# Regrouping the shared-expert units, the softmax exponential and the combines of a fused attention and mixture-of-experts kernel

## Chip, cores and metric

The kernel runs on one core of a Trainium2 chip. The metric is device time in microseconds (us) for one execution, as the median of several. All data is float32 unless said otherwise.

## The reference

The input x is 64 sequences of 128 tokens with 128 features; ctx is 64 sequences of 77 tokens with 96 features. Two gated residual blocks follow each other:

```python
# block 1: cross attention, 16 heads of 8 features
attn = softmax(clip(q @ k.T * 8 ** -0.5, -1e4, 1e4))       # q from layernorm(x), k and v from ctx
x = x + tanh(g_xattn) * ((attn @ v) @ Wo + bo)
# block 2: mixture of 32 experts, 4 per token, and a shared expert
flat = layernorm(x)                                        # 8192 tokens x 128
scores = softmax(flat @ router_w.T + router_bias)
w4, idx4 = top_k(scores, 4); w4 = w4 / w4.sum()
h = silu(flat @ gate_w[e].T) * (flat @ up_w[e].T)          # e in idx4, 128 hidden features
out = sum over the 4 of w4 * (h @ down_w[e].T)
out = out + (silu(flat @ sgate_w.T) * (flat @ sup_w.T)) @ sdown_w.T     # 512 hidden features
x = x + tanh(g_ffn) * out
```

## The kernel before

Every engine has a program of its own, in a fixed order, and meets the others at counting semaphores; `need(engine, semaphore, count)` is a wait, `then_inc` a signal. An engine never goes past an instruction that waits. The kernel has three stages.

**Attention and routing.** A software pipeline (`pipeline`, `step`) takes one image (sequence) per step; in step i, different parts of the work of images i + 2 down to i - 3 stand side by side (`has(k)` says that image i + k exists; the part for image i - 3 is under `has(-3)`). The steps 4 to 59 run in a loop of four.

- TensorE: scores (L968), transpose of the normalised token rows for the router (L976, `x2T_p`), k and v (L958), transposes of the probabilities in three groups (`turn(0)` to `turn(2)`, L920 and L926), the logits matmul (L982, `lg_p`), transpose of xn (L987), which waits for VectorE's `kv_d`, then q, the output projection and the context products (`context`, L943 and L948).
- VectorE: maxima of the scores (L668), `kvbd` (L679: k and v spread to four heads under a mask, 128x616), the logits plus router bias (`lg`, L685), top 4, positions by expert, the difference of score and maximum (L713, into `prob`, 128x616 in each of two halves), the normalised row written four times as `payload` (L753), and the target rows `slot` (L764). `payload` waits until the scatters of the image two earlier have landed.
- ScalarE: Relu of the negated difference (`relu(n)`, L476, the first 256 columns of each of two groups, so 128x512), Relu of the remaining 52 columns of four groups into `ptail` (L481), Exp when the transposed probabilities are copied out of PSUM (`fill`, L488), copies of transposes, small Ln and Exp for the layer norms. The copies of the router's row transpose (L551 and L552, `x2T_d`, `x2Ta_d`) stand at the end of the step; the logits matmul waits for both.
- POOL (GpSimd): layer norm of the next image, positions times one-hot, and four scatters an image (L432) of payload rows to `x_rows` in DRAM, which is sorted by expert.

**Experts.** Sorted rows make 288 tiles of 128 rows, in 16 bodies of `U3` = 18 tiles. SyncE loads a tile (`xin`, L350) once the scatter that used its slot a body earlier has landed (`y_sent`). TensorE transposes it (L1067, two tiles ahead), multiplies gate and up (L1072), transposes h (L1077) and multiplies down (L1083, two tiles behind); ScalarE copies and does silu, VectorE multiplies gate by up (L839) and writes y (L845); POOL scatters the 128 rows of y to `y_rows` (L450).

The shared expert is cut into 64 units: 16 chunks of 4 images, 4 units (128 of the 512 hidden features) each. A unit is a gate product and an up product of 512 columns, a silu, a product on VectorE (`shared_hidden` or `mixed_hidden`), and a down product in four parts; after four units `take` or `mixed_take` adds the chunk to x. The first `EARLY` = 2 chunks are computed before the experts. `MID` = 8 chunks are mixed into the bodies: two bodies share a chunk, and the units stand at the tiles `UNIT_AT` = (6, 14) of each body (gate there, up one tile later, down three tiles later). Two bodies make one turn of the loop.

**Tail.** SyncE waits for all y scatters, loads y in 16 chunks of 1 MB into four buffers (L366) and stores each finished chunk (L371). TensorE computes the remaining 6 chunks (24 units, L1036 and L1045). VectorE does their products and, between them, `combine`: four adds of 128x512 (L886) of one loaded chunk. The order there is written out:

```python
for n in range(4 * late, B):
    shared_hidden(n, n % 4)
    if n % 4 == 0 and n > 4 * late:
        take(n // 4 - 1)
    if n >= 4 * late + 4 and ready < n // 4:
        combine(ready)
        ready += 1
take(CHUNKS - 1)
for c in range(ready, CHUNKS):
    combine(c)
```

Of the kernel before, what the change touches and what calls it, by code (L numbers as in the profile page):

```python
# [19 lines left out]
ALU = mybir.AluOpType  # L20
ACT = mybir.ActivationFunctionType
AX_X = mybir.AxisListType.X

B, T, D = 64, 128, 128
# [9 lines left out]
TOKENS = B * T  # L34
CHUNKS = B // 4
EARLY = 2
MID = 8
ROW = D + 2
STRIDE = TOKENS + 128
DUMMY = E * STRIDE  # L40
# [6 lines left out]
TW = EAT + U3 + 2  # L47
EHALF = 12
PER = 2
UNIT_AT = (6, 14)  # L50
PADS_SP = 20
NOWHERE = 1 << 20

# [17 lines left out]
def build(nc, x, ctxT, wkv, wts, vecs, consts, gu, dn, out):  # L71
# [4 lines left out]
    with ExitStack() as stack:  # L76
# [6 lines left out]
        def sems(name, n=2):  # L83
# [110 lines left out]

        ctx_in, sent = sems("ctx_in"), sems("sent")
        names = ("st1_d mv1_d lv1_d rs1_d xc_d xn_d xnT_p xnT_d kv_p kv_d q_p q_d vt_p vt_d s_p mx_d mxc_d diff_d relu_d "
                 "pt_p pt_d pv_p rden_d on_d oT_p oT_d y_p xb_d x1_d st2_d mv2_d lv2_d rs2_d x2_d x2T_p x2T_d x2Ta_d "
                 "lg_p lg_d top_d ntop_d idx_d idxf_d oh_d pre_p pos_d base_d prod_d slotf_d slot_d e4_d "
                 "rse_d gate_d pidx_d dest_d")
        S = {n: sem(n) for n in names.split()}  # L200
        (st1_d, mv1_d, lv1_d, rs1_d, xc_d, xn_d, xnT_p, xnT_d, kv_p, kv_d, q_p, q_d, vt_p, vt_d, s_p, mx_d, mxc_d, diff_d,
         relu_d, pt_p, pt_d, pv_p, rden_d, on_d, oT_p, oT_d, y_p, xb_d, x1_d, st2_d, mv2_d, lv2_d, rs2_d,
         x2_d, x2T_p, x2T_d, x2Ta_d, lg_p, lg_d, top_d, ntop_d, idx_d, idxf_d, oh_d, pre_p, pos_d, base_d, prod_d,
         slotf_d, slot_d, e4_d, rse_d, gate_d, pidx_d, dest_d) = S.values()

# [11 lines left out]
        def need(eng, s, count):  # L217

            if not isinstance(count, int) or count > 0:
                eng.wait_ge(s, count)  # L220
# [37 lines left out]
            count = n[u // len(places) + 2]  # L258
            return ins._wait_ge(places[u % len(places)], count)

        def bodies(body, fori):

            body(0, 0, 0, first=True)
            body(1, 0, 1)
            with fori(1, MID - 1) as c:
                body(2 * c, c, 0)
                body(2 * c + 1, c, 1)
            body(TG - 2, MID - 1, 0)
            body(TG - 1, MID - 1, 1, last=True)

        def numbers(eng, numbers_sb, at, n, top):

# [187 lines left out]
        def _(act):  # L460
# [8 lines left out]
            def step(i, u, has):  # L469
# [1 line left out]


                def relu(n):
                    p = prob[:, u, 2 * n:2 * n + 2, 0:128 * CH]
                    need(act, diff_d, 2 * i + n + 1)
                    nc.scalar.activation(p, p, ACT.Relu, scale=-1.0).then_inc(relu_d, 1)  # L476

                def relu_tails():
                    need(act, diff_d, 2 * i)
                    need(act, pt_p, FILLS * (i - 1))  # L480
                    nc.scalar.activation(ptail[:, o, :, 0:TAIL], prob[:, o, :, 128 * CH:GK], ACT.Relu,  # L481
                                         scale=-1.0).then_inc(relu_d, 1)

                def fill(f):
                    n = 4 if f < FILLS - 1 else NG // 2
                    need(act, pt_p, FILLS * (i - 1) + f + 1)
                    need(act, pv_p, FILLS * (i - 2) + f + 1)
                    nc.scalar.activation(pT[:, f, 0:n, :].rearrange("p a b -> p (a b)"), ps_p[:, 0:n * T], ACT.Exp,  # L488
                                         scale=-1.0).then_inc(pt_d, 1)

                if has(-1):
                    relu_tails()
                if has(2):
                    m = i + 2
                    need(act, mv1_d, m + 1)
# [40 lines left out]
                if has(1):  # L536
                    need(act, vt_p, i + 2)
                    need(act, pv_p, FILLS * i)
                    nc.scalar.copy(vt[:, o, :, :, 0:GH * HD],
                                   ps_f[:, 0:CH * D].rearrange("p (c g d) -> p c g d", c=CH, g=NG))  # L540
                    for m in range(2):
                        rows = slice(64 * m, 64 * m + TAIL)
                        r = nc.scalar.copy(vtail[rows, o, :, m, 0:GH * HD],
                                           ps_f[rows, CH * D:(CH + 1) * D].rearrange(
                                               "p (g m d) -> p g m d", m=2, d=GH * HD)[:, :, m, :])
                    r.then_inc(vt_d, 1)
                if has(-2):
# [42 lines left out]
            def body(j, c, half, first=False, last=False):  # L590
                n = counts(act, j, U3 // PER + 1)
                for u in range(U3):
                    silu(n, u)
                    if not (first and u == 0):
                        h_turned(n, u - 1)
                    if not (last and u >= U3 - 2):
                        evac(n, u + 2)
                    if u in UNIT_AT:
                        mixed_silu(c, 2 * half + UNIT_AT.index(u))

            for u in range(2):
                evac(counts(act, 0, 1), u)
            bodies(body, act.Fori)
            h_turned(counts(act, TG - 1, U3 // PER), U3 - 1)


# [5 lines left out]
        def _(dve):  # L612
# [25 lines left out]
            def step(i, u, has):  # L638
# [223 lines left out]
            def body(j, c, half, first=False, last=False):  # L862
                n = counts(dve, j, U3 // PER)
                for u in range(U3):
                    hidden(n, u)
                    if not (first and u < 2):
                        result(n, u - 2)
                    if u - 2 in UNIT_AT:
                        mixed_hidden(c, 2 * half + UNIT_AT.index(u - 2))
                if half:  # L870
                    mixed_take(c)

            bodies(body, dve.Fori)
            for u in range(2):
                result(counts(dve, TG), u - 2)

# [12 lines left out]
            ready = 0  # L889
            for n in range(4 * late, B):  # L890
                shared_hidden(n, n % 4)
                if n % 4 == 0 and n > 4 * late:
                    take(n // 4 - 1)
                if n >= 4 * late + 4 and ready < n // 4:
                    combine(ready)
                    ready += 1
            take(CHUNKS - 1)
            for c in range(ready, CHUNKS):
                combine(c)

        @block.tensor
        def _(pe):
# [7 lines left out]
            def step(i, u, has):  # L910
                o = 1 - u

                def turn(f):
                    m = i - 1
                    need(pe, relu_d, 3 * m + f + 1)
                    need(pe, pt_d, FILLS * m + f)
                    if f < FILLS - 1:
                        for n in range(4):
                            g, c = divmod(4 * f + n, CH)
                            r = nc.tensor.transpose(ps_p[:, n * T:(n + 1) * T], prob[:, o, g, 128 * c:128 * (c + 1)],  # L920
                                                    ident)
                    else:

                        for n in range(NG // 2):
                            two = ptail[:, o, 2 * n:2 * n + 2, :].rearrange("p m k -> p (m k)")
                            r = nc.tensor.transpose(ps_p[:, n * T:(n + 1) * T], two, ident)  # L926
                    r.then_inc(pt_p, 1)
# [185 lines left out]
            def body(j, c, half, first=False, last=False):  # L1113

                es = numbers(pe, tab_sb, j * TW + EAT, EHALF, E - 1)
                n, n16 = counts(pe, j, U3 // PER + 1), counts(pe, j, 2, dma=True)
                for u in range(U3):
                    gate_up(n, u, es[u + 2])
                    if u in UNIT_AT:
                        mixed_gate(c, 2 * half + UNIT_AT.index(u))  # L1120
                    if u - 1 in UNIT_AT:
                        mixed_up(c, 2 * half + UNIT_AT.index(u - 1))
# [6 lines left out]
                    if u - 3 in UNIT_AT:  # L1129
                        mixed_down(c, 2 * half + UNIT_AT.index(u - 3))  # L1130
# [7 lines left out]

            for u in range(2):
                turn_x(counts(pe, 0, 1, dma=True), counts(pe, 0, 1), u)  # L1140
            bodies(body, pe.Fori)


            for u in range(PER):
# [65 lines left out]
```

## Time and profile before

| | us |
|---|---|
| median of 3 runs | 1082.5 (1080.21 to 1084.99) |
| the profiled execution, its own time | 1080.21 |
| its span, first to last instruction | 1078.3 |
| TensorE matmul busy | 954.1 (88%) |
| VectorE busy | 736.7 (68%) |
| ScalarE busy | 613.7 (57%) |
| GpSimd (POOL) busy | 682.5 (63%) |
| mean granted TensorE clock | 0.976 of full speed |

In the profile PE is TensorE's matmul, PEld its weight load, DVE VectorE, ACT ScalarE, SPq SyncE's DMA queue; times are in us from the span's start. A row of a timeline gives start, duration, engine, line of the kernel, operation, output and inputs, shape and count, and in brackets the idle time before it with what ended it. TensorE is busy nearly throughout, but a busy share is an average over the three stages.

### The profile page before, as it was taken

The numbers are of one execution on the slowest core, as the hardware profiler recorded it, in microseconds if no ns is written. First come the engines' busy times: TensorE is split into PE (matmuls) and PEld (weight loads), VectorE is DVE, ScalarE is ACT, GpSimd is POOL, SyncE is SP. The second block draws the span as 40 slices with busy tenths as digits, with TensorE's granted clock in tenths as the row PEclk, the third lists the DMA queues.
The fourth block names the chain that finished last, engine by engine and source line by source line (L and its number), as shares of the span: only waits on it lengthen the run. The fifth ranks groups of instructions, "written<-read, shape, count | busy, mean of one in ns | idle before, by whom it ended". The sixth has DMA issues, their size and how long they took to land.

```text
span 1078.3 us, 26023 instructions
## 1 busy us (share of the span) xinstructions
PE 954.1 (88%) x6592; PEld 727.2 (67%) x6593; DVE 736.7 (68%) x2513; ACT 613.7 (57%) x2213; POOL 682.5 (63%) x947
## 2 busy tenths in 40 slices
PE   4998888888888988888868999999999999999976
PEld 2777777777777777777654766666676676766544
DVE  3788898898888988988755444444444444444796
ACT  3676677777667777777531555555555555554111
POOL 1276777777767777777666476777777777777000
PEclk9999999999999999999869899999999999999999
DMA  5511111111111111112213333333333333330893
GB/s 157 194 40 33 34 39 38 33 39 38 33 33 37 40 33 36 38 35 73 100 37 99 97 99 93 93 93 90 95 93 94 92 93 93 91 96 23 299 363 118
DMA packets 90278, 90.42 MB, mean 84 GB/s; under 512 B 21277, under 2 KB 71562, under 8 KB 89860
## 3 DMA queue, kind: packets, MB, share of 16 engines
q1 hardware_dynamic: 72452, 55.34, 18.0%
q0 software_dynamic: 17792, 34.67, 9.9%
q8 instruction: 17, 0.28, 0.1%
q14 instruction: 17, 0.14, 0.0%
HBM read 49.72 MB, written 42.31 MB: 85 GB/s over the span
## 4 chain that ended last, share of the span: by engine, by line
PE 43%; issue 16%; DVE 16%; DMA 12%; POOL 10%; ACT 1%; POOLq 1%; SPq 0%; DVEq 0%; ACTq 0%
PE ps L1072 11%; DMA x_rows<-payload,slot 11%; POOL x_rows L432 9%; PE ps L1083 9%; DVE payload L753 3%; PE ps L1109 3%; PE ps L1067 3%; PE ps L1077 3%; PE ps L1099 3%; PE ps L1093 3%; PE ps L1036 2%; DVE kvbd L679 2%; PE ps L1045 2%; PE ps L943 1%; DVE x_all L886 1%
## 5 line engine op out<-in xcount | busy, mean ns | idle before, releaser
L450 POOL DMA_INDIRECT y_rows<-y_sb,xin x288 | 283.1, 983 | 127.6 <-issue 81.9
L432 POOL DMA_INDIRECT x_rows<-payload,slot x256 | 251.2, 981 | 130.2 <-DVE slot L764 67.9
L839 DVE TENSOR_TENSOR h<-sg,ps 128x128 f32<-128x128 f32 x288 | 82.8, 288 | 183.7 <-ACT sg L577 183.7
L1072 PE MATMUL ps<-w_gu,xT 128*128 x576 | 175.7, 387 | 8.3 <-issue 8.3
L1083 PEld LDWEIGHTS ps<-w_dn,hT 128*128 128x128 f32 x576 | 94.3, 189 | 106.0 <-ACT hT L582 73.5
L943 PE MATMUL ps<-vt,pT 128*128 128x108 f32 x1024 | 146.1, 288 | 0.0
L943 PEld LDWEIGHTS ps<-vt,pT 128*128 128x128 f32 x1024 | 131.0, 200 | 11.6 <-issue 11.2
L582 ACT COPY hT<-ps 128x128 f32<-128x128 f32 x288 | 76.4, 265 | 109.6 <-PE ps L1077 107.9
L1083 PE MATMUL ps<-w_dn,hT 128*128 x576 | 129.9, 307 | 8.0 <-DVE y_sb L845 6.0
L577 ACT ACTIVATE sg<-ps 128x128 f32<-128x128 f32 x288 | 80.5, 279 | 72.7 <-PE ps L1072 48.6
L845 DVE TENSOR_SCALAR y_sb<-ps,xin 128x128 f32<-128x128 f32 x288 | 100.0, 347 | 24.1 <-PE ps L1083 22.5
L476 ACT ACTIVATE prob<-prob 128x512 f32<-128x512 f32 x128 | 80.5, 630 | 61.7 <-DVE prob L713 60.2
L488 ACT ACTIVATE pT<-ps 128x512 f32<-128x512 f32 (+1 forms) x192 | 99.7, 519 | 7.7 <-PE ps L920 5.1
L668 DVE TENSOR_REDUCE mx<-ps 128x8 f32<-128x616 f32 x128 | 101.1, 789 | 4.2 <-PE ps L968 3.9
L713 DVE SCALAR_TENSOR_TENSOR prob<-ps,mxc 128x616 f32<-128x616 f32 x128 | 99.6, 779 | 0.1
L1072 PEld LDWEIGHTS ps<-w_gu,xT 128*128 128x128 f32 x576 | 87.8, 193 | 11.6 <-issue 11.6
L920 PE MATMUL ps<-cst,prob 128*128 128x128 f32 x512 | 81.4, 283 | 0.3 <-ACT pT L488 0.3
L1067 PE MATMUL ps<-cst,xin 128*128 128x128 f32 x288 | 79.2, 275 | 2.7 <-DMA xin<-x_rows 2.2
L572 ACT COPY xT<-ps 128x128 f32<-128x128 f32 x288 | 78.3, 272 | 5.4 <-PE ps L1067 5.4
L1077 PE MATMUL ps<-cst,h 128*128 128x128 f32 x288 | 78.8, 274 | 0.0
L987 PE MATMUL ps<-cst,xn 128*128 128x128 f32 x64 | 21.6, 337 | 59.3 <-DVE kvbd L679 59.3
L562 ACT ACTIVATE ssg<-ps 128x512 f32<-128x512 f32 x32 | 19.1, 597 | 81.2 <-PE ps L1036 81.2
(136 smaller groups left out, 2011.9 us busy)
## 6 DMA issues: line engine op xcount, KB each, us to landing
xin<-x_rows SPq DMA_DIRECT2D x288, 65.0 KB, 1.8
w_gu<-y_rows SPq DMA_DIRECT2D x16, 1024.0 KB, 7.7
y_rows<-y_sb,xin POOLq DMA_INDIRECT x288, 2.3
w_gu<-in_gu SPq DMA_DIRECT2D x2, 2048.0 KB, 9.6
x_rows<-payload,slot POOLq DMA_INDIRECT x256, 2.4
out<-x_all SPq DMA_DIRECT2D x16, 256.0 KB, 5.0
w_dn<-in_dn SPq DMA_DIRECT2D x1, 2048.0 KB, 8.5
ctx_sb<-in_ctxT SPq DMA_DIRECT2D x64, 29.2 KB
```

The costliest lines, as they stand in the source:

```text
L432: nc.gpsimd.indirect_dma_start(x_rows, bass.IndirectOffsetOnAxis(ap=slot[:, v, k:k + 1], axis=0), payload[:, v, k, :], None).then_inc(sent ...
L450: nc.gpsimd.indirect_dma_start(y_rows, bass.IndirectOffsetOnAxis(ap=xin[:, u, D:D + 1].bitcast(U32), axis=0), y_sb[:, u, :], None, bounds_ ...
L488: nc.scalar.activation(pT[:, f, 0:n, :].rearrange("p a b -> p (a b)"), ps_p[:, 0:n * T], ACT.Exp, scale=-1.0).then_inc(pt_d, 1)
L668: nc.vector.reduce_max(mx[:, 2 * GH * n:2 * GH * (n + 1)].rearrange("p (g a) -> p g a", a=GH), ps[:, 2 * n:2 * n + 2, 0:GK].rearrange("p g ...
L713: nc.vector.scalar_tensor_tensor(out=prob[:, u, 2 * n:2 * n + 2, :].rearrange("p g (a k) -> p g a k", a=GH), in0=ps[:, 2 * n:2 * n + 2, 0: ...
L839: nc.vector.tensor_tensor(h[:, u % 2, :], sg[:, u % 2, :], ps_gu[u % 2][:, H:2 * H], ALU.mult).then_inc(h_d[u % PER], 1)
L845: nc.vector.tensor_scalar(y_sb[:, u % U3, :], ps_dn[:, 0:D], xin[:, u % U3, D + 1:ROW], None, ALU.mult).then_inc(y_d[u % PER], 1)
L943: r = nc.tensor.matmul(ps_o[:, at:at + 3 * GC], pT[:, f, n, :], vt[:, o, c, near:near + 3, :].rearrange("p g c -> p (g c)"), start=f == 0 ...
L1067: after(nc.tensor.transpose(ps_xT[:, 0:128], xin[:, u % U3, 0:D], ident), xin_in, n16, u).then_inc(xT_p[u % PER], 1)
L1072: after(nc.tensor.matmul(ps_gu[u % 2][:, 0:2 * H], xT[:, u % 2, :], w_gu[:, bass.ds(e * (2 * H), 2 * H)], start=True, stop=True), xT_d, n, ...
L1077: after(nc.tensor.transpose(ps_hT[:, 0:128], h[:, u % 2, :], ident), h_d, n, u).then_inc(hT_p[u % PER], 1)
L1083: after(nc.tensor.matmul(ps_dn[:, 0:D], hT[:, u % 2, :], w_dn[:, bass.ds(e * D, D)], start=True, stop=True), hT_d, n, u).then_inc(dn_p[u % ...
```

## The change

Four edits in one:

1. In attention, Exp is applied in SBUF ahead of the transposes (`exp(n)`, on the 128x512 that Relu has written, and `exp_tails`), and the copies out of PSUM (`fill`) are plain. Relu covers all 616 columns. `exp(0)` stands in ScalarE's order ahead of the copies of the router's row transpose, `exp(1)` behind them. The transposes wait for `exp_d`.
2. VectorE adds the router bias to the logits (`lg`) ahead of `kvbd`, not behind it.
3. `MID` is 9 and `UNIT_AT` (1, 6, 10, 14): each of the first nine bodies takes a whole chunk of the shared expert, the other seven take none. `bodies` loops over single bodies. Five chunks are left for the tail.
4. In the tail, VectorE does one `combine` after each chunk's four products, and the other eleven after the last `take`.

```diff
-MID = 8
+MID = 9
-UNIT_AT = (6, 14)
+UNIT_AT = (1, 6, 10, 14)
...
+        def bodies(eng, body):
+
+            body(0, shared=True, first=True)
+            with eng.Fori(1, MID) as j:
+                body(j, shared=True)
+            with eng.Fori(MID, TG - 1) as j:
+                body(j, shared=False)
+            body(TG - 1, shared=False, last=True)
...
                 def relu(n):
-                    p = prob[:, u, 2 * n:2 * n + 2, 0:128 * CH]
+                    p = prob[:, u, 2 * n:2 * n + 2, :]
...
+                def exp(n):
+
+                    need(act, relu_d, 2 * i + n + 1)
+                    p = prob[:, u, 2 * n:2 * n + 2, 0:128 * CH]
+                    nc.scalar.activation(p, p, ACT.Exp, scale=-1.0).then_inc(exp_d, 1)
+
+                def exp_tails():
+
+                    need(act, relu_d, 2 * i)
+                    nc.scalar.activation(ptail[:, o, :, 0:TAIL], prob[:, o, :, 128 * CH:GK], ACT.Exp,
+                                         scale=-1.0).then_inc(exp_d, 1)
...
-                    nc.scalar.activation(pT[:, f, 0:n, :].rearrange("p a b -> p (a b)"), ps_p[:, 0:n * T], ACT.Exp,
-                                         scale=-1.0).then_inc(pt_d, 1)
+                    nc.scalar.copy(pT[:, f, 0:n, :].rearrange("p a b -> p (a b)"), ps_p[:, 0:n * T]).then_inc(pt_d, 1)
...
+                if has(0):
+                    exp(0)
                 if has(-2):
...
                     nc.scalar.copy(x2T_all[:, bass.ds((i - 2) * T, T)], ps_b[:, 0:T]).then_inc(x2Ta_d, 1)
+                if has(0):
+                    exp(1)
...
                 if has(0):
                     maxima(0)
+                if has(-3):
+                    need(dve, lg_p, i - 2)
+                    nc.vector.tensor_tensor(lg[:, :], ps_b[:, 0:E], vec[:, V_RB:V_RB + E], ALU.add).then_inc(lg_d, 1)
...
-                if has(-3):
-                    need(dve, lg_p, i - 2)
-                    nc.vector.tensor_tensor(lg[:, :], ps_b[:, 0:E], vec[:, V_RB:V_RB + E], ALU.add).then_inc(lg_d, 1)
...
-                    need(pe, relu_d, 3 * m + f + 1)
+                    need(pe, exp_d, 3 * m + f + 1)
...
             late = EARLY + MID
...
+            for c in range(late, CHUNKS):
+                for u in range(4):
+                    shared_hidden(4 * c + u, u)
+                    if u == 0 and c > late:
+                        take(c - 1)
+                combine(c - late)
             take(CHUNKS - 1)
-            for c in range(ready, CHUNKS):
+            for c in range(CHUNKS - late, CHUNKS):
                 combine(c)
```

## Rows read from the trace of the kernel before

**Rows 1.** Timeline of attention steps, DVE, POOL and PE.

```profile
295.94 0.55 DVE L753 TENSOR_SCALAR payload<-x_all,mv,rs 128x512 f32 x1 [0.78 <-DMA x_rows<-payload,slot]
...
305.88 1.04 POOL L432 DMA_INDIRECT x_rows<-payload,slot  x1 [0.95 <-DVE slot L764]
305.96 0.31 PE L982 MATMUL ps<-w,x2T 128*128 128x32 f32 x2
...
306.36 0.79 DVE L679 TENSOR_TENSOR kvbd<-ps,cst 128x616 f32<-128x616 f32 x1
307.07 0.18 DVE L685 TENSOR_TENSOR lg<-ps,vec 128x32 f32<-128x32 f32 x1
...
312.19 0.55 DVE L753 TENSOR_SCALAR payload<-x_all,mv,rs 128x512 f32 x1 [0.81 <-DMA x_rows<-payload,slot]
```

**Rows 2.** Waits from 100 to 500 us, 49 steps: total us, times, longest.

```profile
PE ps L987 <- DVE kvbd L679: 48.6, 49, 1.5
ACT prob L476 <- DVE prob L713: 47.8, 49, 1.1
...
DVE payload L753 <- DMA x_rows<-payload,slot: 27.5, 39, 0.9
ACT xnT L505 <- PE ps L987: 27.5, 47, 0.7
```

**Rows 3.** Timeline of PE, bodies of 18 tiles: starts of the x transposes.

```profile
643.34 0.27 PE L1067 MATMUL ps<-cst,xin 128*128 128x128 f32 x1
...
647.52 0.27 PE L1067 MATMUL ps<-cst,xin 128*128 128x128 f32 x1
...
651.87 0.27 PE L1067 MATMUL ps<-cst,xin 128*128 128x128 f32 x1
...
655.33 0.27 PE L1067 MATMUL ps<-cst,xin 128*128 128x128 f32 x1
...
657.50 0.27 PE L1067 MATMUL ps<-cst,xin 128*128 128x128 f32 x1
...
660.72 0.27 PE L1067 MATMUL ps<-cst,xin 128*128 128x128 f32 x1
...
693.25 0.27 PE L1067 MATMUL ps<-cst,xin 128*128 128x128 f32 x1
```

**Rows 4.** Timeline of POOL: two scatters 20 apart, and the last one.

```profile
759.41 0.98 POOL L450 DMA_INDIRECT y_rows<-y_sb,xin  x1 [1.88 <-issue]
...
785.18 0.98 POOL L450 DMA_INDIRECT y_rows<-y_sb,xin  x1 [0.30 <-issue]
...
997.18 0.98 POOL L450 DMA_INDIRECT y_rows<-y_sb,xin  x1 [0.30 <-issue]
```

**Rows 5.** Timeline of the tail, SyncE's queue, PE and DVE.

```profile
999.43 2.48 SPq L366 DMA_DIRECT2D w_gu<-y_rows  x4
...
1002.10 1.88 PE L1036 MATMUL ps<-x2T_all,w 128*128 128x512 f32 x4
...
1004.71 1.88 PE L1036 MATMUL ps<-x2T_all,w 128*128 128x512 f32 x4
...
1008.33 2.86 DVE L886 TENSOR_TENSOR x_all<-x_all,w_gu 128x512 f32<-128x512 f32 x4
...
1072.67 2.87 DVE L886 TENSOR_TENSOR x_all<-x_all,w_gu 128x512 f32<-128x512 f32 x4
```

**Rows 6.** The page's costliest groups: busy us, mean ns, idle before.

```profile
L476 ACT ACTIVATE prob<-prob 128x512 f32<-128x512 f32 x128 | 80.5, 630 | 61.7 <-DVE prob L713 60.2
```

**Rows 7.** DMA: GB/s in 40 slices; issues with KB and us to landing.

```profile
GB/s 157 194 40 33 34 39 38 33 39 38 33 33 37 40 33 36 38 35 73 100 37 99 97 99 93 93 93 90 95 93 94 92 93 93 91 96 23 299 363 118
...
xin<-x_rows SPq DMA_DIRECT2D x288, 65.0 KB, 1.8
w_gu<-y_rows SPq DMA_DIRECT2D x16, 1024.0 KB, 7.7
```

**Rows 8.** Busy us of each engine in one window, granted clock, DMA share, GB/s.

```profile
540.00:600.00 60.00, 44.89 (x218) 31.05 (x217) 28.68 (x108) 16.62 (x51) 33.00 (x43) 0.77 0.27 76
```

More of the change, by code:

```diff
@@ L196, in build @@
         names = ("st1_d mv1_d lv1_d rs1_d xc_d xn_d xnT_p xnT_d kv_p kv_d q_p q_d vt_p vt_d s_p mx_d mxc_d diff_d relu_d "
-                 "pt_p pt_d pv_p rden_d on_d oT_p oT_d y_p xb_d x1_d st2_d mv2_d lv2_d rs2_d x2_d x2T_p x2T_d x2Ta_d "
+                 "exp_d pt_p pt_d pv_p rden_d on_d oT_p oT_d y_p xb_d x1_d st2_d mv2_d lv2_d rs2_d x2_d x2T_p x2T_d x2Ta_d "
                  "lg_p lg_d top_d ntop_d idx_d idxf_d oh_d pre_p pos_d base_d prod_d slotf_d slot_d e4_d "
@@ L201, in build @@
         (st1_d, mv1_d, lv1_d, rs1_d, xc_d, xn_d, xnT_p, xnT_d, kv_p, kv_d, q_p, q_d, vt_p, vt_d, s_p, mx_d, mxc_d, diff_d,
-         relu_d, pt_p, pt_d, pv_p, rden_d, on_d, oT_p, oT_d, y_p, xb_d, x1_d, st2_d, mv2_d, lv2_d, rs2_d,
+         relu_d, exp_d, pt_p, pt_d, pv_p, rden_d, on_d, oT_p, oT_d, y_p, xb_d, x1_d, st2_d, mv2_d, lv2_d, rs2_d,
          x2_d, x2T_p, x2T_d, x2Ta_d, lg_p, lg_d, top_d, ntop_d, idx_d, idxf_d, oh_d, pre_p, pos_d, base_d, prod_d,
@@ L259, in after @@
             return ins._wait_ge(places[u % len(places)], count)
[L261 to L269, printed above, removed]
+        def bodies(eng, body):
[5 more added lines that the diff above has]
+            body(TG - 1, shared=False, last=True)
         def numbers(eng, numbers_sb, at, n, top):
@@ L473, in relu @@
                 def relu(n):
-                    p = prob[:, u, 2 * n:2 * n + 2, 0:128 * CH]
+                    p = prob[:, u, 2 * n:2 * n + 2, :]
                     need(act, diff_d, 2 * i + n + 1)
                     nc.scalar.activation(p, p, ACT.Relu, scale=-1.0).then_inc(relu_d, 1)
[L478 to L482, printed above, removed]
+                def exp(n):
[6 more added lines that the diff above has]
+                                         scale=-1.0).then_inc(exp_d, 1)
                 def fill(f):
@@ L487, in fill @@
                     need(act, pv_p, FILLS * (i - 2) + f + 1)
-                    nc.scalar.activation(pT[:, f, 0:n, :].rearrange("p a b -> p (a b)"), ps_p[:, 0:n * T], ACT.Exp,
-                                         scale=-1.0).then_inc(pt_d, 1)
+                    nc.scalar.copy(pT[:, f, 0:n, :].rearrange("p a b -> p (a b)"), ps_p[:, 0:n * T]).then_inc(pt_d, 1)
                 if has(-1):
-                    relu_tails()
+                    exp_tails()
                 if has(2):
@@ L588, in mixed_silu, with body @@
                 nc.scalar.activation(ssg[:, k % 2, :], ps_g[:, :], ACT.Silu).then_inc(ssg_d, 1)
-            def body(j, c, half, first=False, last=False):
+            def body(j, shared, first=False, last=False):
                 n = counts(act, j, U3 // PER + 1)
@@ L597, in body @@
                         evac(n, u + 2)
-                    if u in UNIT_AT:
-                        mixed_silu(c, 2 * half + UNIT_AT.index(u))
+                    if shared and u in UNIT_AT:
+                        mixed_silu(j, UNIT_AT.index(u))
             for u in range(2):
                 evac(counts(act, 0, 1), u)
-            bodies(body, act.Fori)
+            bodies(act, body)
             h_turned(counts(act, TG - 1, U3 // PER), U3 - 1)
@@ L860, in mixed_take, with body @@
                                                op0=ALU.mult, op1=ALU.add).then_inc(take_d, 4)
-            def body(j, c, half, first=False, last=False):
+            def body(j, shared, first=False, last=False):
                 n = counts(dve, j, U3 // PER)
@@ L867, in body @@
                         result(n, u - 2)
[L868 to L873, printed above, removed]
+                    if shared and u - 2 in UNIT_AT:
+                        mixed_hidden(j, UNIT_AT.index(u - 2))
+                if shared:
+                    mixed_take(j)
+            bodies(dve, body)
             for u in range(2):
@@ L888, in _ @@
             late = EARLY + MID
[L889 to L896, printed above, removed]
+            for c in range(late, CHUNKS):
[4 more added lines that the diff above has]
+                combine(c - late)
             take(CHUNKS - 1)
-            for c in range(ready, CHUNKS):
+            for c in range(CHUNKS - late, CHUNKS):
                 combine(c)
@@ L1111, in mixed_down, with body @@
                                      stop=k == NS - 1 and q == 3).then_inc(sy_p, 1)
-            def body(j, c, half, first=False, last=False):
+            def body(j, shared, first=False, last=False):
                 es = numbers(pe, tab_sb, j * TW + EAT, EHALF, E - 1)
@@ L1118, in body @@
                     gate_up(n, u, es[u + 2])
[L1119 to L1122, printed above, removed]
+                    if shared and u in UNIT_AT:
+                        mixed_gate(j, UNIT_AT.index(u))
+                    if shared and u - 1 in UNIT_AT:
+                        mixed_up(j, UNIT_AT.index(u - 1))
                     if not (first and u < 2):
@@ L1128, in body @@
                         turn_x(n16, n, u + 2)
-                    if u - 3 in UNIT_AT:
-                        mixed_down(c, 2 * half + UNIT_AT.index(u - 3))
+                    if shared and u - 3 in UNIT_AT:
+                        mixed_down(j, UNIT_AT.index(u - 3))
                     if u == EHALF - 3:
@@ L1140, in _ @@
                 turn_x(counts(pe, 0, 1, dma=True), counts(pe, 0, 1), u)
-            bodies(body, pe.Fori)
+            bodies(pe, body)
             for u in range(PER):
```

## The prediction

> **What bounds the kernel now.** I read the table by stage first, then waits and timeline inside each stage, because the kernel has three stages with three different limits.
>
> *Attention and routing (up to about 565 us).* One step per image, 64 images. Two payload writes lie two steps and 16.25 us apart: a step is 8.12 us [rows 1]. Who waits last is seen in the same rows: VectorE's payload write waits for a landing of the scatters into x_rows, and the first scatter of the next image (305.88) has waited 0.95 us for the slot that VectorE makes right behind that payload. So the step is a ring: landing, payload, slot, four scatters on POOL, landing. The waits of 49 steps say what has room [rows 2]: VectorE waited 27.5 us (0.6 a step), TensorE 48.6 us at the transpose of xn for VectorE's kvbd (1.0 a step), ScalarE 47.8 us for the score difference and 27.5 us for xnT (1.5 a step together). None of the three sets the pace, but none has much room.
>
> *Experts (592 to 995 us).* TensorE is never free; its pace is read from the starts of the x transpose, one per tile [rows 3]. Four plain tiles, 647.52 to 651.87, take 4.35 us: 1.0875 us a tile. POOL's scatter of y runs beside it. Where POOL has a backlog (20 intervals from 759.41 to 785.18) a scatter starts every 1.289 us whatever else happens [rows 4]. Hence a tile without shared work costs POOL more than TensorE, and the shared-expert units, two a body, are what lifts TensorE above POOL.
>
> *Tail.* After the last scatter (997.18) SyncE issues the y loads at 999.43, the first combine starts at 1008.33, the last at 1072.67 and takes 2.87 us [rows 4, 5]. From 1008 on VectorE works without a pause, combines between the shared units' products; TensorE's unit takes 2.61 us (1002.10 to 1004.71) and fits beside it.
>
> **The change part by part.**
>
> **1. Attention.** ScalarE gets two Exp of 128x512 in SBUF a step. The nearest row is the Relu of the same tile, 0.630 us [rows 6]. The Relu grows from 512 to 616 columns: 0.09 us each at that row's rate. The copy that replaces Exp in the three fills reads the same PSUM columns, I charge nothing; the tail Exp takes the tail Relu's place. Sum: 2 x 0.63 + 2 x 0.09 = 1.44 us a step on ScalarE, against the 1.5 us of waits just named, so it fits, barely. The x2T copy now stands behind the first Exp, and TensorE's logits matmul waits for it.
>
> The moved logits add matters more. VectorE is in order, so kvbd now stands behind an add that waits for the logits matmul. In the rows of [rows 1] that matmul ends at 305.96 + 0.31 = 306.27, kvbd ended at 306.36 + 0.79 = 307.15, and the transpose of xn on TensorE waits for kvbd. From the end of kvbd round to the end of the next logits matmul TensorE needs 306.27 + 8.12 - 307.15 = 7.24 us. That ring was open; now it closes over the add and kvbd: 7.24 + 0.07 (semaphore) + 0.12 (the add, issue to issue) + 0.79 = 8.22 us. It is just above 8.12: +0.10 us a step, over 61 steps +6 us. Bounds: 0, if TensorE makes up the difference in its short waits (then the POOL ring still holds 8.12; a gain is excluded, because nothing in that ring is touched), and +0.4 us a step, +24 us, if the delays of Exp and of the add stand behind one another.
>
> **2. Expert bodies.** Price of a unit on TensorE [rows 3]: gate and up stretch two tiles (651.87 to 655.33, 3.46 us) by 1.29 us; a down in mid-body stretches two tiles (657.50 to 660.72, 3.22 us) by about 1.0 us; the down at the body's end with the loop's turn stretches two tiles (643.34 to 647.52, 4.18 us) by 2.01 us. Check on the pair of bodies of before, 643.34 to 693.25 = 49.9 us: 36 x 1.0875 + 4 x 1.29 + 2 x 1.0 + 2.01 leaves 1.6 us for the edge without a loop's turn, plausible. A body then takes 24.95 us, sixteen 399 us.
>
> After: nine bodies with four units: 18 x 1.0875 + 4 x 1.29 + 3 x 1.0 + 2.01 = 29.75 us, together 268 us. Seven bodies without: TensorE could do one in about 20.6 us (18 x 1.0875 and 1.0 for the edge without its down), but POOL needs 18 x 1.289 = 23.2 us; an xin slot is loaded again only when its scatter has landed, so TensorE can lead by less than 18 tiles. The seven take 162.4 us by POOL. Sum 430 us: the last scatter starts **+30 us** later, at about 1027. Bounds +24 (each body 0.7 us cheaper, the edge at the 1.6 us just found) and +36 (as much dearer). More shared work per body does not pay: four units are more in all (36 against 32), but POOL's free time under the early bodies is lost and lacking under the late ones.
>
> **3. Tail.** A slot's next tile is transposed after the scatter landed (2.25 us, by 997.18 and 999.43), and 1.8 us of load [rows 4, 5, 7], with issue 4.5 us. The last tile is turned at 1027 - 23.2 + 4.5 = 1008, its result is out at about 1013, and TensorE does the units of chunk 11 by 1013 + 4 x 2.61 = 1024. Then combine(0) stands in VectorE's queue, ahead of every further unit. It needs the y loads, which need all scatters: 1027 + 2.25 + 7.7 [rows 7] = 1037. VectorE stands still for 13 us with 16 units behind it, and TensorE stops two products ahead. combine(0) ends at 1040.
>
> From there the loop is TensorE's again: 16 units at 2.61 us, less the two products done ahead, plus 3 us for the clock: 41.5 us, to 1082; combines 1 to 3 hide between them. Then combine(4), take and combines 5 to 15 stand bare: 12 x 2.8 + 1.1 = 34.7 us, to 1116.5. The last store ends 2.8 us after (1078.3 against 1075.5 now): 1119.3. So 92 us behind the last scatter instead of 81: **+11 us**, although four units fewer are left; before, the combines hid TensorE's units, one for one, now eleven come when TensorE has nothing left. Bounds +5 (no clock loss, early loads) and +20 (loads bind).
>
> The 3 us for the clock: in 540 to 600 us, with TensorE waiting, the granted clock averaged 0.77 [rows 8], a part of the stretch at the lower of the two levels, 1.2 GHz; I charge a few us of doubled matmul time after the 11 us pause. The Trainium skill (TensorE: Matmul & The Clock Gate, What's actually happening) says that the throttled state is the default and activity releases it; by that the pause ends at 1.2 GHz, as I charge. By a clock that stayed up, the sum would be 3 us less.
>
> **Sum.** 1078.3 + 6 + 30 + 11 = 1125.3 us span; the profiled execution's own time is 1080.2, 1.9 above its span: 1127. The median of the runs shown is 1082.5, 2.3 above the profiled one; I leave that in the range. Something over 0.5% (5 us) can be told from no change here.
>
> **The rivals.**
>
> *ScalarE or the closed ring sets the attention step (0.17).* For it: 1.44 us added against 1.5 us of waits in two places, and fill 0 of the next step comes 0.7 us later in the queue; a late fill delays the transposes and the context product. Against: the waits are spread where the work is added. At +0.4 us a step and more: 1127 + 18 = 1145, up to 1160.
>
> *The last combines are bound by loads (0.10).* A combine takes in 1.05 MB and a store carries 0.26 MB. At the best slice seen, 363 GB/s [rows 7], that is 3.6 us, not 2.8: over the eight chunks not loaded ahead +6 us, 1133. Against: that slice was served on demand, with a combine every 3.4 us. The Trainium skill (DMA: Bandwidth & Descriptors, Where 436 GB/s comes from) puts HBM transfers of one core at about 358 GB/s; by that the estimate is the same 3.7 us a chunk, so it speaks for this rival.
>
> *The change pays in the attention stage, and the end is not slower (0.05).* With the logits earlier, top, one-hot and positions come about 0.5 us sooner. If the wait at the slot were for the positions, not for the landing, the step would shorten. It decides from 0.75 us a step on (61 x 0.75 = 46): 1080. Against: 305.88 waits for the slot, which is queued behind the payload, and the payload's waits are landings in 39 of 49 steps [rows 1, 2].
>
> *The change does less than it says (0.03).* POOL's scatter might take 1.0 us once nothing else presses; then pure bodies run at TensorE's 20.6 us the last scatter starts near 1010 and the end, 17 us sooner than in the forecast, is about 1110. Against: the 20 equal intervals of [rows 4].
>
> **How the numbers follow.** The forecast has 0.65: 1127, its own range 1114 to 1138. With the rivals above it, 8 in 10 lie in 1112 to 1146. Faster 0.03, same 0.02, slower 0.95: only the attention rival ends on the other side.
>
> **What would show it.** Steps of 8.1 to 8.3 us in attention, with the logits add waiting for the matmul and TensorE's wait for kvbd below 1.0 us. x transposes of body starts 29 to 30 us apart for nine bodies; then scatters 1.289 us apart without a gap to about 1030. One wait of 10 us or more ahead of the first combine, products 2.6 us apart with five combines among them, eleven combines in a row at the end. Wrong would be: an attention step above 8.5, or below 8; scatters closer than 1.28 us; combines farther than 3 us apart at the end.

## The result: 5.6% slower, three times the loss in attention that was forecast

The changed kernel takes 1143.66 us, median of 4 runs (1140.38 to 1146.06), against 1082.52 us: ratio 1.056, 95% interval [1.053, 1.060]. The forecast was 1127, range 1112 to 1146. The profiled execution after took 1147.4 us with a span of 1145.5, so it lies 3.7 us above its median, while that of before lies 2.3 us below.

The stages split the 67.2 us between the two spans. The first x transpose of the expert stage, by PE (start, duration, engine, line, operation, output and inputs, count), is at 619.10; in the kernel before the same row stands at 592.63. The second and third rows below are the starts of the third and fourth body; the fourth is the start of the first body without shared work, and the last is one such body later.

```profile
619.10 0.33 PE L1073 MATMUL ps<-cst,xin 128*128 128x128 f32 x1 [2.20 <-DMA xin<-x_rows]
...
678.24 0.27 PE L1073 MATMUL ps<-cst,xin 128*128 128x128 f32 x1
...
707.50 0.27 PE L1073 MATMUL ps<-cst,xin 128*128 128x128 f32 x1
...
882.97 0.27 PE L1073 MATMUL ps<-cst,xin 128*128 128x128 f32 x1
...
905.16 0.27 PE L1073 MATMUL ps<-cst,xin 128*128 128x128 f32 x1
```

POOL's scatters in the bodies without shared work, 20 intervals apart, the second being the last scatter of the kernel, which answers to 997.18 in [rows 4]:

```profile
1027.46 0.98 POOL L449 DMA_INDIRECT y_rows<-y_sb,xin  x1 [0.30 <-issue]
...
1053.22 0.98 POOL L449 DMA_INDIRECT y_rows<-y_sb,xin  x1 [0.30 <-issue]
```

| | before | after | forecast |
|---|---|---|---|
| attention and routing, to the first x transpose | 592.6 | 619.1 (+26.5) | +6 |
| from there to the last scatter | 404.6 | 434.1 (+29.6) | +30 |
| from there to the end | 81.1 | 92.3 (+11.2) | +11 |

**Expert bodies.** A body with four units takes 29.26 us (678.24 to 707.50; forecast 29.75), nine take 263.9. A body without takes TensorE 21.8 to 22.2 us (22.2 from 882.97 to 905.16), not 20.6, but POOL's scatters go at 1.288 us apart, 23.2 us a body, and arrive last, as forecast.

**Tail.** VectorE's timeline answers to [rows 5]: 10.15 us of waiting for the loads ahead of combine 0, which starts 7.9 us behind the last scatter instead of 11.2, then 4.30 us of waiting for TensorE, and at the end eleven combines in a row (x20 is five of them).

```profile
1061.13 2.87 DVE L894 TENSOR_TENSOR x_all<-x_all,w_gu 128x512 f32<-128x512 f32 x4 [10.15 <-DMA w_gu<-y_rows]
...
1070.53 0.69 DVE L781 TENSOR_TENSOR hs<-ssg,ps 128x512 f32<-128x512 f32 x1 [4.30 <-PE ps L1042]
...
1108.88 13.98 DVE L894 TENSOR_TENSOR x_all<-x_all,w_gu 128x512 f32<-128x512 f32 x20
1123.24 2.87 DVE L894 TENSOR_TENSOR x_all<-x_all,w_gu 128x512 f32<-128x512 f32 x4 [0.39 <-DMA w_gu<-y_rows]
...
1139.85 2.87 DVE L894 TENSOR_TENSOR x_all<-x_all,w_gu 128x512 f32<-128x512 f32 x4 [0.43 <-DMA w_gu<-y_rows]
```

Combines 10 to 15 wait 0.38 to 0.51 us each for their load, 2.7 us in all, and start 3.2 to 3.4 us apart: the rival of the loads is there, at less than half the size. From 1126 to 1139 us loads and stores together moved 391 GB/s, more than the 363 of [rows 7] and more than the 358 that the prediction took from the Trainium skill (DMA: Bandwidth & Descriptors, Where 436 GB/s comes from); here the measurement decides. The 4.30 us, 2.4 more than the 1.92 that is usual there, and a granted clock of 0.74 between 1060 and 1080 us bear out the 3 us that were charged for the clock:

```profile
1060.00:1080.00 20.00, 14.99 (x59) 9.61 (x60) 11.37 (x22) 2.39 (x4) 0.00 (x0) 0.74 0.73 257
```

**Attention.** Here the forecast misses. The waits of the changed kernel from 100 to 500 us (total us, times, longest), against [rows 2]:

```profile
PE ps L993 <- DVE kvbd L690: 47.8, 48, 1.2
...
ACT prob L475 <- DVE prob L721: 39.1, 47, 1.5
DVE lg L684 <- PE ps L988: 31.4, 47, 0.8
```

VectorE hardly waits for landings any more (2.2 us in 4 steps, where it was 27.5 us in 39); it waits 0.7 us a step for the logits matmul. The chain that ended last (start, us, what) goes round through TensorE, the logits add and kvbd:

```profile
347.50 0.22 PE ps L988 x2
347.72 0.02 issue
347.74 0.04 DVE lg L684
347.78 0.07 issue
347.85 0.80 DVE kvbd L690
348.65 0.04 issue
348.69 0.33 PE ps L993
...
355.79 0.23 PE ps L988 x2
```

One round is 8.29 us. That looks like the ring of the prediction, 0.07 us longer than worked out; the experiments say that this reading is too simple. A second part is the clock. From kvbd to kvbd, 13 steps of the profiled execution take over 9 us, most of them 9.7 to 10.0; in that of before 5 do. Two successive steps by window (busy us of PE, PEld, DVE, ACT and POOL with counts, granted clock, DMA share, GB/s):

```profile
435.90:444.10 8.20, 7.21 (x65) 5.87 (x65) 7.24 (x28) 6.87 (x23) 5.88 (x10) 1.00 0.11 36
444.10:454.00 9.90, 8.91 (x66) 7.52 (x66) 7.34 (x28) 7.14 (x23) 6.71 (x13) 0.83 0.09 30
```

The step in which the clock fell took 1.7 us more. As estimates, eight more such steps at 1.5 us (9.8 less 8.29) are 12 of the 26.5 us, and 61 steps at 0.18 us (8.29 less 8.11, as four steps of the loop before take 32.43 us) are 11. How many steps lose the clock differs from run to run, so medians serve below.

### The profile page after: what moved, and what is told of

It reads as the page before. It is cut to its first block, busy times and chain, and to the rows that moved or that the text cites. A ratio compares the mean times of both kernels' runs of the same rounds, so it can differ in the third digit from the quotient of the medians.

```text
span 1145.5 us, 26191 instructions
## 1 busy us (share of the span) xinstructions
PE 975.9 (85%) x6592; PEld 741.5 (65%) x6593; DVE 740.7 (65%) x2510; ACT 688.6 (60%) x2341; POOL 681.1 (59%) x947
## 4 chain that ended last, share of the span: by engine, by line
PE 75%; DVE 8%; issue 6%; DMA 5%; POOL 3%; ACT 1%; SPq 0%; POOLq 0%; DVEq 0%; ACTq 0%
PE ps L1078 11%; PE ps L949 10%; PE ps L1089 9%; PE ps L926 6%; DVE kvbd L690 4%; PE ps L974 4%; PE ps L1115 3%; PE ps L964 3%; PE ps L1099 3%; PE ps L1105 3%; PE ps L1073 3%; PE ps L1083 3%; PE ps L1042 2%; DMA w_gu<-y_rows 2%; PE ps L954 2%
## 5 line engine op out<-in xcount | busy, mean ns | idle before, releaser
L949 PE MATMUL ps<-vt,pT 128*128 128x108 f32 x1024 | 149.7, 293 | 0.0
L949 PEld LDWEIGHTS ps<-vt,pT 128*128 128x128 f32 x1024 | 134.8, 205 | 11.4 <-issue 11.1
L475 ACT ACTIVATE prob<-prob 128x616 f32<-128x616 f32 x128 | 91.6, 717 | 53.4 <-DVE prob L721 53.1
L853 DVE TENSOR_SCALAR y_sb<-ps,xin 128x128 f32<-128x128 f32 x288 | 100.0, 347 | 26.5 <-PE ps L1089 25.8
L493 ACT COPY pT<-ps 128x512 f32<-128x512 f32 (+1 forms) x192 | 97.5, 508 | 8.1 <-PE ps L926 5.6
L926 PE MATMUL ps<-cst,prob 128*128 128x128 f32 x512 | 86.7, 295 | 1.9 <-ACT pT L493 1.0
L481 ACT ACTIVATE prob<-prob 128x512 f32<-128x512 f32 x128 | 81.1, 635 | 1.5
L993 PE MATMUL ps<-cst,xn 128*128 128x128 f32 x64 | 21.9, 342 | 62.5 <-DVE kvbd L690 62.4
```

The source lines that it names most:

```text
L493: nc.scalar.copy(pT[:, f, 0:n, :].rearrange("p a b -> p (a b)"), ps_p[:, 0:n * T]).then_inc(pt_d, 1)
L853: nc.vector.tensor_scalar(y_sb[:, u % U3, :], ps_dn[:, 0:D], xin[:, u % U3, D + 1:ROW], None, ALU.mult).then_inc(y_d[u % PER], 1)
L949: r = nc.tensor.matmul(ps_o[:, at:at + 3 * GC], pT[:, f, n, :], vt[:, o, c, near:near + 3, :].rearrange("p g c -> p (g c)"), start=f == 0 ...
```

## The experiments

### Which edit is it: a1_exp, a2_lg, b1_bodies_tail, b2_bodies

A ring is a closed chain of waits and work that leads from one step to the same place in the next. Where several rings run side by side, the longest sets the step.

All four ran on one chip with 13 runs of the kernel before (1083.23 us). a1_exp is edit 1 alone:

```diff
+                if has(0):
+                    exp(0)
...
+                if has(0):
+                    exp(1)
```

> The kernel before with edit 1 alone (Exp in SBUF ahead of the transposes, the wider Relu, plain fills); the logits add stays behind kvbd. Ring theory (the attention stage is slower because TensorE's round trip is closed over the moved logits add and kvbd): the step stays at 8.1 us, paced by the landings of the scatters, and the time is 1082 to 1087 us. Queue theory (the two Exp in ScalarE's queue are what is late): the step is 8.3 us or more and most of the 26 us that the attention stage lost show here, 1100 to 1110 us.

Measured: 1100.42 us, ratio 1.017 [1.015, 1.019], 17.2 us more. The ring theory falls here; of the queue theory the step holds, while the loss is 17 us and not most of 26. The longer step, 0.18 us in 61 steps, is 11 of the 17; how the other 6 divide between the clock and the stage's first and last steps is open. a2_lg is edit 2 alone:

```diff
                 if has(0):
                     maxima(0)
+                if has(-3):
+                    need(dve, lg_p, i - 2)
+                    nc.vector.tensor_tensor(lg[:, :], ps_b[:, 0:E], vec[:, V_RB:V_RB + E], ALU.add).then_inc(lg_d, 1)
```

> The kernel before with edit 2 alone (the logits add ahead of kvbd on VectorE). Ring theory: the step is 8.2 to 8.3 us, VectorE waits for the logits matmul in nearly every step, and each fall of the granted clock costs its full length; 1097 to 1107 us. Queue theory: without the Exp the logits matmul is in time, the step stays at 8.1 us, 1082 to 1087 us.

Measured: 1085.12 us, ratio 1.002 [1.001, 1.004]. By itself the moved add costs 2 us. The ring over kvbd is as long as it is in the changed kernel because one Exp comes ahead of the copies for the router and both come ahead of the next fill 0. In a1_exp, where the add stands in its old place, the step is 8.3 us all the same, and its chain shows another ring, over ScalarE:

```profile
345.81 0.20 ACT vtail L548
346.03 0.21 ACT vtail L548
346.26 0.33 ACT prob L482
...
346.91 0.27 ACT x2T L558
347.18 0.17 ACT x2T_all L559
347.34 0.53 ACT prob L482
347.87 0.27 ACT ptail L487
348.14 0.19 ACT lv L502
348.49 0.59 ACT pT L494
...
349.22 0.63 PE ps L929 x4
349.85 0.22 PE ps L1006 x2
350.07 0.22 PE ps L1010 x2
350.29 0.88 PE ps L952 x8
...
354.10 0.21 ACT vtail L548
```

L482 is Exp, L494 fill 0, L929 TensorE's second group of transposes, which waits for fill 0; the context products end ahead of the copies of v (L544, vtail L548), and the round is closed: 354.10 - 345.81 = 8.29 us. At the same time ScalarE waits 39.1 us in 48 steps for the score difference (47.8 in 49 before). That wait lies outside the round and helps nothing.

b1_bodies_tail is the changed kernel with the attention of before (edits 3 and 4), b2_bodies has the tail order of before too (edit 3):

```diff
-MID = 8
+MID = 9
-UNIT_AT = (6, 14)
+UNIT_AT = (1, 6, 10, 14)
```

> The changed kernel with the attention stage of before, so edits 3 and 4 alone. By the prediction's terms: the last scatter +30 us and the tail +11 us, so 1124 us (1118 to 1130). If the two groups of edits are not additive, because the expert stage starts in another state behind another attention stage, it lies 5 us or more away from 1143.7 - 26.5 = 1117.

> As the one before, but with the tail order of before (a combine after every unit as soon as possible), so edit 3 alone. Scatters again end +30 us. If the combines in a row at the end are what costs the tail its 11 us, the VectorE-bound tail comes back: combine 0 starts at about 1037, then 15 products, 5 takes and 16 combines at about 3.6 us a pair, end at about 1098 span, 1100 us time (1096 to 1106), 20 us or more below the kernel with edit 4. If the order is not what costs (the loads are), the two differ by less than 8 us.

Measured: 1125.24 us (1.040 [1.038, 1.042]) and 1102.28 us (1.017 [1.014, 1.020]). So the prediction's 41 us for edits 3 and 4 are 42.0; the order of the combines alone is 23.0 of them, and edit 3 alone 19.0. In the old tail order edit 3 gets 11 us of its 30 back from the chunk that the tail has less to do. The attention edits are 1143.66 - 1125.24 = 18.4 us, of which a1_exp shows 17.2. The parts add up: 17.2 + 1.9 + 42.0 = 61.1 us, what the whole change costs. The expectation's 1117, from which b1_bodies_tail lies 8 us away, took the 26.5 us of one profiled execution that lies 3.7 us above its median.

### Is it a ring: e1_half and e2_more

e1_half puts only the first group's Exp into SBUF and leaves the second in the fill; against a1_exp:

```diff
-                if has(0):
-                    exp(1)
...
-                    nc.scalar.copy(pT[:, f, 0:n, :].rearrange("p a b -> p (a b)"), ps_p[:, 0:n * T]).then_inc(pt_d, 1)
+                    if f == 1:
+                        nc.scalar.activation(pT[:, f, 0:n, :].rearrange("p a b -> p (a b)"), ps_p[:, 0:n * T], ACT.Exp,
+                                             scale=-1.0).then_inc(pt_d, 1)
```

> Edit 1 by half: exp(0) and exp_tails in SBUF, but the second group of 128x512 gets its Exp in the fill, as before; one Exp fewer a step on ScalarE than a1_exp. New theory (a ring of its own, ScalarE's copies of v, Exp, x2T, Exp, fill 0, then TensorE's transposes and context products and back to the copies, is 8.3 us with two Exp and replaces the landing ring of 8.1 us): one Exp fewer shortens that ring by 0.54 us to under 8.1, so the landing ring holds again: 1083 to 1086 us. Rival (every Exp costs the step its share, through contention or a lower granted clock): half of the 17 us of a1_exp, 1090 to 1093 us.

e2_more goes the other way, one Exp more a step than a1_exp:

```diff
                 if has(0):
                     exp(1)
+                    nc.scalar.activation(extra[:, 0:480], cst[:, 0:480], ACT.Exp, scale=-1.0)
```

> a1_exp with one more Exp a step (128x480, into a tile nobody reads) behind exp(1) on ScalarE; it leaves out nothing. New theory: it lies in the ring that now sets the step, so all of its 0.51 us is paid, 61 x 0.51 = 31 us: 1128 to 1134 us. Rival (share by share): another 8 us, 1108 us.

Measured on one chip (before 1080.66): e1_half 1082.13 us, ratio 1.000 [0.997, 1.003]; e2_more 1198.38 us, 1.108 [1.102, 1.114]. One Exp costs nothing that these runs can tell, two cost 17 us, three 118: a threshold and not a share. The ring accounts for it: from ScalarE's last copy of v to fill 0 the median of the steps is 1.8 us before, 2.2 in e1_half, 2.7 in a1_exp and 3.2 in e2_more. But the third Exp costs some 100 us where 31 were expected. The step of e2_more is 10.25 us. The windows of 400 to 500 us, first a1_exp, then e2_more:

```profile
400.00:500.00 100.00, 89.81 (x762) 72.94 (x760) 88.20 (x321) 81.52 (x260) 71.43 (x119) 0.98 0.11 35
```

```profile
400.00:500.00 100.00, 86.41 (x631) 72.39 (x630) 74.61 (x269) 73.90 (x227) 57.12 (x97) 0.84 0.09 28
```

The granted clock is 0.84 instead of 0.98. The chain of e2_more shows where the low level, 1.2 GHz, falls in each step: right behind the wait for fill 0.

```profile
356.54 1.08 PE ps L932 x4
357.62 0.43 PE ps L1009 x2
358.05 0.43 PE ps L1013 x2
358.47 1.46 PE ps L955 x8
```

In a1_exp the same four took 0.63, 0.22, 0.22 and 0.88 us. That is 1.45 us more, and 8.29 + 0.51 + 1.45 = 10.25 us: the ring with its third Exp, and a fall of the clock in every step. That the longer wait brings the clock down is not shown: it was not tried apart from the ring, and before, TensorE waited 1.0 us a step for kvbd at a granted clock of 0.99.

### What set the step before: d1_four, d2_four_after, f0_prod, f1_prod_four

d1_four gives the payload and the slots four buffers, so that a payload waits for scatters of four images earlier:

```diff
-        payload = sb("payload", [128, 2, TOPK, ROW])
+        payload = sb("payload", [128, 4, TOPK, ROW])
...
-                    need(dve, sent[u], upto(m, u, 64))
+                    p = (quad[0] - 2) % 4
+                    need(dve, sent[p], upto(m, p, 64, 4))
```

> The kernel before with four payload and slot buffers and four landing semaphores instead of two (and four more steps written out ahead of the loop, so that no wait is for zero). If the landing ring is what sets the step of before, it is open now: POOL's own work of a step (four scatters 1.3 us apart, 2.3 us of small operations, the wait ahead of the first scatter) needs about 7.5 us, VectorE 7.3: 7.5 to 7.7 us a step, 1083 - 61 x 0.5 = 1045 to 1060 us. If something else was as late, it stays above 1075 us.

> The changed kernel with the same four buffers. New theory: the changed kernel's step is set by rings over ScalarE, TensorE and VectorE, not by the landings, so the buffers change little: 1138 to 1144 us. If the landings still set its step, it gains 25 us or more, like the kernel before: under 1120 us.

Measured: d1_four 1067.60 us, 0.986 [0.981, 0.992]; d2_four_after 1134.65 us, 1.049 [1.043, 1.055]. Both missed the ranges expected, by 8 and by 3 us. d2_four_after gains 9 us on the changed kernel and not 25, and its step stays at 8.3 us, so the landings do not set that step. In d1_four the first and the last steps of the stage gained some 10 us, the loop nothing. In d1_four four steps still take 32.4 us. Its chain:

```profile
351.85 1.04 POOL x_rows L437
...
355.74 0.96 POOL x_rows L437
...
356.73 0.46 POOL x_all L408
357.19 0.35 POOL xc L414
...
357.97 0.62 POOL prod L423
...
358.62 0.29 DVE slotf L764
...
359.99 1.04 POOL x_rows L437
```

From first scatter to first scatter, 8.14 us, the round goes through POOL's own order: four scatters, three operations of the next image's layer norm, then prod, which VectorE's slot needs, which the next scatters need. Two rings were tied at 8.1 us, and the prediction had seen one. f0_prod moves prod to the head of POOL's step and keeps two buffers, f1_prod_four has both:

```diff
+                if has(-3):
+                    m = i - 3
+                    need(pool, pos_d, m + 1)
+                    nc.gpsimd.tensor_tensor(prod[:, :, :], onehot[:, :, :],
+                                            pos[:, :].unsqueeze(1).broadcast_to([128, TOPK, E]),
+                                            ALU.mult).then_inc(prod_d, 1)
                 if has(0):

                     need_first(pool, xn_d, i + 1)
```

> The kernel before with one move: POOL's product of one-hot and positions (prod) stands first in its step, ahead of the three layer-norm operations, two payload buffers as before. Theory now (two rings are tied at 8.1 us: the landing ring, and a ring in POOL's own order, slot, four scatters, layer norm, prod, back to VectorE's slot): this shortens only the second, so the step stays at 8.1 us and the time at 1078 to 1084 us. Rival (POOL's order alone sets the step): 1045 to 1065 us.

> The same move on top of d1_four (four payload and slot buffers), so that both rings of the tie are shorter. Theory: the step falls to 7.4 to 7.7 us, set by POOL's work or VectorE's, and 61 x 0.5 = 30 us come off d1_four: 1030 to 1045 us. Rival (a third thing is tied too, TensorE's or ScalarE's round): 1060 to 1068 us, like d1_four.

Measured on one chip (before 1081.93): f0_prod 1081.68 us, 1.000 [0.998, 1.002]; f1_prod_four 1044.03 us, 0.967 [0.963, 0.970]. Neither ring's cure helps the loop alone. Together they take 38 us off, of which d1_four had 13 alone, none of them in the loop, so some 25 us come from the loop: four steps take 30.8 us instead of 32.4. f1_prod_four beats both kernels. Its granted clock from 100 to 480 us was 1.00.

### Does the Exp ring stand by itself: h1_exp_fast

> f1_prod_four with edit 1 on top (Exp in SBUF ahead of the transposes). Theory: the ring over ScalarE and TensorE that edit 1 closes is 8.3 us long whatever POOL and the buffers do, so the step goes from about 7.5 back to 8.3 us, and 45 to 55 us are lost where the same edit lost 17 on the kernel before: 1088 to 1098 us. Rival (edit 1 adds a fixed 17 us of work): 1058 to 1064 us.

Edit 1 on top of f1_prod_four, with the same lines as a1_exp. Measured: 1094.72 us (1086.30 to 1099.14, 10 runs), 1.010 [1.008, 1.013] of before. The same edit that cost 17 us on the old kernel costs 49 to 51 on the fast one (1094.72 - 1044.03, or each against its own runs of before); in the profiled execution the step is 8.3 us again. The expectation counted from a step of 7.5 us, but f1_prod_four has 7.7, so the step alone gives 61 x 0.6, some 36 us. In the profiled executions 6 steps against 1 take over 9 us, at a granted clock of 0.98 against 1.00: the number was met with the clock's help.

### Is it the place of the heavy bodies: g1_late

```diff
-            body(0, shared=True, first=True)
-            with eng.Fori(1, MID) as j:
-                body(j, shared=True)
-            with eng.Fori(MID, TG - 1) as j:
-                body(j, shared=False)
-            body(TG - 1, shared=False, last=True)
+            body(0, shared=False, first=True)
+            with eng.Fori(1, PURE) as j:
+                body(j, shared=False)
+            with eng.Fori(PURE, TG - 1) as j:
+                body(j, shared=True)
+            body(TG - 1, shared=True, last=True)
```

> b2_bodies with the bodies in the other order: the seven bodies without shared units first, the nine with four units last; same work, same tail. Theory (POOL's free time under the heavy bodies is lost because it comes before the backlog): now the backlog comes first and is worked off under the heavy bodies, TensorE saves the lead it may take, some 10 us: 1088 to 1096 us against 1102. Rival (the expert stage is slower for the loop's more frequent turns or for the heavy bodies as such, whatever their place): within 4 us of b2_bodies.

Measured: 1091.93 us, 1.010 [1.007, 1.014] of before (1081.93), where b2_bodies had 1.017: 9 to 10 us less with the same work. POOL's free time is worth something only behind its backlog. From the first x transpose to the last scatter it is 422.1 us here, 434.2 in b2_bodies and 404.6 before, so the place of the heavy bodies is 12 of the 30 us. The other 18 are about what TensorE's own bodies give as an estimate: 9 x 29.26 + 7 x 21.9 = 417 against 16 x 24.95 = 399.

## Why the prediction was right or wrong

**Sign and size.** Slower was forecast at 0.95 and came. The time lies inside the range, near its upper end, 16.7 us above the number and outside the forecast's own range to 1138. The wide range reaches it only by the rivals above the forecast.

**Expert bodies, right.** +30 forecast, +29.6 in the profile; the price of a unit from the stretched pairs of tiles held to 0.5 us a body. Small misses cancel in the total: the sum's 430 less 399 is 31 and not 30, the nine bodies took 263.9 us and not 268, and the rest, to the last scatter, came out longer (170.2 us against 162.4 for seven bodies). The edge of a body without shared work was taken at 1.0 us and is over 2 (21.9 us a body), which did not matter, as POOL is later. b2_bodies and g1_late show the mechanism.

**Tail, right, with some luck in the number.** +11 forecast, +11.2 in the profile, and b1_bodies_tail puts edits 3 and 4 together at +42.0 against 41. b2_bodies shows that it is the order of the combines. But combine 0 ended 10.8 us behind the last scatter where 13 were forecast, and the stretch from combine 4 to the last combine took 37.7 us instead of 34.7; the two misses cancel.

**Attention, wrong.** The forecast was +6; the medians say +18.4, the profiled execution +26.5. Three things failed.

The step that failed first is the one in part 1, "1.44 us a step on ScalarE, against the 1.5 us of waits just named, so it fits, barely". It set the work added against the sum of an engine's waits. But work fits into a wait only if the wait lies on the round that the work lengthens. The two Exp stand between the copies of v and fill 0; on that stretch ScalarE had 0.3 us of waiting a step (L551 for TensorE's L976, 14.4 us in 48 steps), and the two waits that were named lie elsewhere. The round was some 0.7 us short of binding, as an estimate: two Exp lengthen the stretch by 0.9 us (1.8 to 2.7), so without them it is 7.4 us long, against a step of 8.11. One Exp is free, the second lifts the step to 8.29. The rival "ScalarE or the closed ring sets the attention step" described this, at 0.17. Its price of 0.4 us a step was twice the 0.18 of the loop, so its 1145 lies near the result in part by luck.

Then the price of the closed ring, "7.24 + 0.07 + 0.12 + 0.79 = 8.22". The sum is close to the 8.29 of the changed kernel, but for another reason: a2_lg, where the ring is closed just so, stays at 8.1 us, and VectorE still waits 23.8 us in 42 steps for the landings: the closed ring is then no longer than the landing ring (the bound of 0). Only with the Exp ahead of the copies does it reach 8.29, the length that a1_exp has without edit 2. Edit 2 is worth 2 us, not 6. The signs set down for this step, a step of 8.1 to 8.3 us and an add that waits for the matmul, came all the same; they could not tell the two rings apart.

Last, the clock had no term in this stage. Before, four steps with a fall in them mostly took 33.6 us against 32.4 without, in the changed kernel 34.8 against 33.2. That fits with TensorE's 1.0 us of waiting a step taking up part of a fall while the landing ring sets the pace, and with a round through TensorE paying all of it; this was not tried by itself. That a step at 0.83 takes 9.90 us was measured; how much of the 18.4 us it makes in the medians is open.

**What bounded the kernel before, half right.** "So the step is a ring: landing, payload, slot, four scatters" was true, but a second ring through POOL's order was as long, 8.14 us (f0_prod, d1_four). The reading of waits could not show it: the wait at the slot is the last link of both.

**Rivals.** The loads at the end were there with 2.7 us instead of 6; combines farther than 3 us apart had been set down as a sign of being wrong, and six of the last eleven are. "The change pays in the attention stage" and "POOL's scatter might take 1.0 us" are excluded: the step grew, and 20 scatters again lie 1.288 us apart.

## What to carry to other kernels

Do not weigh added work against an engine's total of waits: follow the round that the work lengthens, and see how much shorter it is than the round that sets the pace; a wait elsewhere on the same engine is no cover. When one ring is opened and nothing happens, look for a second of the same length before dropping the idea; here each of two cures was worth nothing in the loop and the two together some 25 us there. Spare time of an engine that works off a queue can be used only behind its backlog, so light bodies come first. Work that needs no loads goes ahead of the wait for them.

## What the hardware showed that was not expected

One more Exp on ScalarE took TensorE's clock down in every step: with 0.7 us of waiting for fill 0 a step (a1_exp) the granted clock stayed at 0.98 to 1.00, with 1.2 us (e2_more) it was 0.84 and every step paid 1.45 us more. The Trainium skill (TensorE: Matmul & The Clock Gate, What's actually happening) holds that the throttle follows how busy TensorE has been; the trace agrees in direction, as the low level sets in behind the longer wait. Of the some 100 us for an Exp of 0.51 us, 31 are the ring (61 x 0.51), and the rest goes with the lower clock. What in the longer step brings the clock down stays open.
